# Decoder on eight cores: first steps of samples 2 and 3 in the memory of the raw weights, own buffers for input 1 and for the rope of the keys, a new order of all steps, 14 instead of 16 identity products

**Profile.** How to read it: one execution, slowest core, us unless ns; L and a number is a source line. 1 busy time by engine, 2 the same in 40 slices (tenths; PEclk the granted TensorE clock), 3 DMA queues, 4 the chain that set the end, 5 groups by cost and what they waited for, 6 DMA issues and landing times.

```text
span 619.0 us, 22358 instructions; the slowest of 8 cores (612.6 to 619.0 us)
## 1 busy us (share of the span) xinstructions
PE 581.0 (94%) x10088; PEld 339.5 (55%) x10088; DVE 407.6 (66%) x744; ACT 388.8 (63%) x689; POOL 117.5 (19%) x251
## 2 busy tenths in 40 slices
...
## 3 DMA queue, kind: packets, MB, share of 16 engines
...
## 4 chain that ended last, share of the span: by engine, by line
PE 80%; DVE 6%; ACT 6%; DMA 3%; SPq 2%; issue 2%; POOL 1%; DVEq 0%; POOLq 0%; ACTq 0%
PE banks L1366 43%; PE banks L1360 37%; ACT probs L1002 2%; DMA node_t<-in_units 2%; DVE neg_max L1258 2%; DMA row_out<-in_bout 1%; ACT late_scores L1042 1%; SPq L746 1%; PE banks L1501 1%; DMA out_y<-x_tok 1%; DVE context_t L1293 1%; SPq L743 0%; ACT k_heads L942 0%; POOL x_tok L809 0%; DVE node_t L1344 0%
## 5 line engine op out<-in xcount | busy, mean ns | idle before, releaser
L1002 ACT ACTIVATE probs<-banks 128x1024 f32<-128x1024 f32 (+1 forms) x160 | 145.4, 938 | 37.1 <-PE banks L1360 35.9
L840 POOL TENSOR_TENSOR neg_max<-neg_max 128x8 f32<-128x8 f32 (+1 forms) x144 | 36.0, 251 | 353.0 <-DVE neg_max L1258 315.8
L1258 DVE TENSOR_REDUCE neg_max<-banks 128x4 f32<-128x1024 f32 x64 | 78.1, 1222 | 35.3 <-PE banks L1360 35.2
L1042 ACT ACTIVATE late_scores<-banks 128x1024 f32<-128x1024 f32 x64 | 65.5, 1023 | 44.7 <-PE banks L1360 43.3
L1360 PE MATMUL banks<-k_heads,q_heads 32*128 32x256 f32 (+1 forms) x1152 | 81.4, 397 | 7.0 <-ACT k_heads L942 2.9
L1360 PE MATMUL banks<-q_heads,k_heads 32*128 32x256 f32 (+1 forms) x1152 | 83.5, 398 | 4.1 <-DVE context_t L1272 1.3
L1258 DVE TENSOR_REDUCE neg_max<-late_scores 128x4 f32<-128x1024 f32 x64 | 77.5, 1212 | 6.2 <-ACT late_scores L1042 6.0
L1360 PEld LDWEIGHTS banks<-k_heads,q_heads 32*128 32x128 f32 x1152 | 52.9, 188 | 34.8 <-issue 18.9
L1360 PEld LDWEIGHTS banks<-q_heads,k_heads 32*128 32x128 f32 (+1 forms) x1152 | 51.5, 179 | 34.5 <-issue 15.2
L1304 DVE TENSOR_TENSOR n_tok<-probs 128x512 f32<-128x512 f32 x48 | 33.1, 689 | 34.4 <-ACT probs L1002 22.2
L1360 PE MATMUL banks<-probs,v_full 128*32 128x256 f32 x768 | 50.7, 382 | 0.1
...
## 6 DMA issues: line engine op xcount, KB each, us to landing
...
```

The costliest lines, as they stand in the source:

```text
L840: done(pool.tensor_tensor(max_columns(s, j, g, n), max_columns(s, j, g, n - 1), upper_columns(s, j, g, n - 1), ALU.subtract), "max_split", ...
L1002: done(act.activation(probs_of(b, j, g, p)[0:rows, :, 0:kt, :] .rearrange("p c k t -> p c (k t)"), psum[0:rows, b0:b0 + 2, 0:kt * T], ACT. ...
L1042: done(act.activation(late_scores[s][:, :, :], psum[:, b0:b0 + 2, :], ACT.Copy), "late_kept", a)
L1258: last = dve.reduce_max(maxima, scores.rearrange("p c (q t) -> p c q t", q=QT), AX_X, negate=True)
```

**Old kernel.**

| what | before |
|---|---|
| time, median of 3 | 619.51 us (618.65 to 620.31) |
| the profiled execution, its own time | 620.83 us |
| its span by the profile (slowest core) | 619.0 us |
| spans of the 8 cores | 612.6 to 619.0 us |
| mean granted TensorE clock of the slowest core | 0.983 |
| TensorE busy | 581.0 us (94%) |
| VectorE, ScalarE, GpSimd busy | 407.6, 388.8, 117.5 us |
| the chain of waits that ended last | TensorE 80%, VectorE 6%, ScalarE 6%, DMA 3% |

**Computes.**

```python
def reference(x, ctx_1024, ...):
    def _L0_attn_ref(x, Wqkv, bqkv, Wout, bout):
        ...
        q = _apply_rope(q, cos, sin)
        k = _apply_rope(k, cos, sin)
        attn = jax.nn.softmax(jnp.einsum('bhqd,bhkd->bhqk', q, k) / scale, axis=-1)
        ...
    def _L0_ffn_ref(inputs, ew, act_w, We, be, Wq, Wk, Wv, Wo, ln_g, ln_b):
        ...
        for c in range(NUM_NOD):
            nsrc = min(c + 1, MAX_PREV)
            snode = c - nsrc
            ...
            q = ew[c, 0] * (nodes[in_q] @ We[eq] + be[eq])
            k = ew[c, 1] * (nodes[in_k] @ We[ek] + be[ek])
            v = ew[c, 2] * (nodes[in_v] @ We[ev] + be[ev])
            o = _mha(q, k, v, Wq[c], Wk[c], Wv[c], Wo[c])
            nodes[c] = act_w[c] * o + q
            ...
        return _layernorm(out, ln_g, ln_b)
    x = x + _L0_attn_ref(_layernorm(x, axis=-1), L0_attn_Wqkv, ...)
    x = x + _L0_xattn_ref(_layernorm(x, axis=-1), ctx_1024, ...)
    x = x + _L0_ffn_ref(_layernorm(x, axis=-1), ...)
    return x
```

**Modification.** Samples 2 and 3 now start in memory of their own: once the raw weights of self- and cross-attention have been taken over into the form in which the products read them, their places hold the normalized input, the three parts of the queries' rope (`w_qkv`) and input 3 (`w_x`). Input 1 is loaded straight into `x_tok[1]`; the keys' rope has the buffers `key_in` and `key_turned`, shared by all samples, and its cosine product moves from GpSimd to VectorE. The whole of ORDER is new (the same 1777 steps in another order, with other banks); of it the start and the place where samples 2 and 3 begin are shown. In TensorE's own order, of 596 steps, the first transposes of sample 2 move from place 295 to 256, those of sample 3 from 316 to 290.

```diff
@@ ORDER @@
-LOADX0 LW0 LT0 LW2 LW3 LT1 LNS0.0 CL0 LNP0.0 WP0 LNN0.0 SG0 TR0.0@1+16 RB0@6 TRE0.0 Q0.0@1 RE0 XB0.0 QB0.0 K0.0@2 QI0.0 LOADX1
-LW1 QX0.0 QC0.0 QS0.0 KI0.0 LU0 RB1@7 LOADC1 QA0.0 V0.0@5 LU1 WP1 LOADC0 KC0.0 LU3 LU2 KX0.0 WS0 K1.1@0 KS0.0 VE0.0 WS1
-K0.1@1 KA0.0 LNS1.0 KH0.0 LU5 LW6 RE1 LNP1.0 KI0.1 S0.0.0@42 KI1.1 LU4 LNN1.0 SM0.0.0 MX0.0.0.0 TR1.0@7 TRE1.0 S0.0.1@02
-MX0.0.0.1 WS3 Q1.0@7 MX0.0.1.0 SM0.0.1 NM0.0.0 LU7 QB1.0 WS5 MX0.0.1.1 S0.0.2@02 QI1.0 LU9 NM0.0.1 K1.0@6 SM0.0.2
-...
-PV0.7.0@0 NR1.6.1 EX0.7.1.0 OB1.6.0@1 EX0.7.1.1 OB1.6.1 PS0.7.0 NE1.6 PV0.7.1@6 RC0.7.0 PA0.7.1.0 Q1.7@2 PA0.7.1.1
-NR0.7.0 QB1.7 PS0.7.1 QH1.7.0 OB0.7.0 RC0.7.1 LNN2.0 S1.7.0@04 NR0.7.1 TR2.0@3 SM1.7.0 MX1.7.0.0 RB2@6 QH1.7.1 MX1.7.0.1
-TRE2.0 OB0.7.1 S1.7.1@24 RE2 NM1.7.0 FA0 Q2.0@6 SM1.7.1 LNS0.7 MT1.7.0@7 QB2.0 MR1.7.0 FC0 LNP0.7 ST1.7.0@40 QI2.0
-MX1.7.1.1 QC2.0 QX2.0 V1.7@6 EX1.7.0.1 MX1.7.1.0 QS2.0 EX1.7.0.0 K2.0@7 FN0.0 VE1.7 FN0.1 NM1.7.1 STORE0.0 PA1.7.0.1
-STORE0.1 QA2.0 K2.1@6 KI2.0 PA1.7.0.0 MT1.7.1@1 PV1.7.0@3 MR1.7.1 KX2.0 KC2.0 PS1.7.0 ST1.7.1@04 RC1.7.0 XB2.0 KI2.1
-NR1.7.0 OA1.7@7 EX1.7.1.0 KS2.0 LOADX3 EX1.7.1.1 KA2.0 OB1.7.0 PA1.7.1.1 KH2.0 PV1.7.1@6 PA1.7.1.0 LNS3.0 S2.0.0@40
-PS1.7.1 LNP3.0 SM2.0.0 MX2.0.0.0 S2.0.1@20 LNN3.0 MX2.0.0.1 TR3.0@4 TRE3.0 MX2.0.1.0 NM2.0.0 SM2.0.1 Q3.0@4 RC1.7.1
-QB3.0 MX2.0.1.1 S2.0.2@02 QI3.0 NR1.7.1 NM2.0.1 QC3.0 MT2.0.0@4 SM2.0.2 K3.0@5 QX3.0 MX2.0.2.0 MR2.0.0 QS3.0 KI3.0
-ST2.0.0@20 QA3.0 KX3.0 KC3.0 V2.0@6 EX2.0.0.0 MX2.0.2.1 EX2.0.0.1 KS3.0 OB1.7.1 VE2.0 KA3.0 S2.0.3@02 FA1 KH3.0
-...
+LOADX0 LW0 LOADX1 LT0 CL0 LNS0.0 LW2 LNP0.0 LW1 LNN0.0 WP0 TR0.0@0+14 TRE0.0 LNS1.0 LU1 Q0.0@6 LU3 LW3 QB0.0 LNP1.0 SG0
+K0.0@3 QI0.0 LNN1.0 LT1 QX0.0 QC0.0 TR1.0@2 LU0 KI0.0 QS0.0 LOADC0 V0.0@5 TRE1.0 KX0.0 LOADC1 KC0.0 KS0.0 RB0@2 WS1
+Q1.0@4 LU5 KA0.0 V1.0@3 QA0.0 KH0.0 RE0 VE0.0 S0.0.0@60 VE1.0 QB1.0 SM0.0.0 MX0.0.0.0 WS3 S0.0.1@20 MX0.0.0.1 K1.0@5 LU7
+MX0.0.1.0 SM0.0.1 NM0.0.0 QI1.0 WP1 RB1@3 KI1.0 QC1.0 S0.0.2@60 WS0 MX0.0.1.1 K0.1@2 LU4 MX0.0.2.0 SM0.0.2 NM0.0.1
+...
+EE0.6.0 NR1.5.0 EE0.6.1 Q0.6@7 PS1.5.1 OB1.5.0@3 RC1.5.1 QB0.6 NR1.5.1 K2.1@6 QH0.6.0 OB1.5.1 S0.6.0@04 NE1.5 OA1.6@3
+SM0.6.0 MX0.6.0.0 QH0.6.1 MX0.6.0.1 S0.6.1@40 EE1.6.1 EE1.6.0 NM0.6.0 Q1.6@7 SM0.6.1 MX0.6.1.0 QB1.6 KI2.1 MX0.6.1.1
+NB4@6 QH1.6.0 QH1.6.1 MT0.6.0@5 S1.6.0@20 NBE4 MR0.6.0 EB1.6 ST0.6.0@46 SM1.6.0 MX1.6.0.0 NM0.6.1 EB0.6 TR2.0@1
+EX0.6.0.0 MX1.6.0.1 K1.7@3 EX0.6.0.1 PA0.6.0.0 NM1.6.0 TRE2.0 PA0.6.0.1 MT0.6.1@5 PV0.6.0@0 MR0.6.1 ST0.6.1@64 PS0.6.0
+EX0.6.1.0 Q2.0@1 RC0.6.0 K0.7@2 EX0.6.1.1 NR0.6.0 PA0.6.1.1 QB2.0 PA0.6.1.0 PV0.6.1@0 QI2.0 PS0.6.1 QX2.0 K2.0@5 RC0.6.1
+KH0.7 NR0.6.1 OB0.6.0@1 KI2.0 MT1.6.0@6 OB0.6.1 KX2.0 MR1.6.0 KH1.7 KS2.0 S1.6.1@64 NE0.6 ST1.6.0@02 SM1.6.1 QS2.0
+MX1.6.1.0 Q0.7@5 EX1.6.0.0 QB0.7 EX1.6.0.1 V1.6@6 QH0.7.1 PA1.6.0.1 QH0.7.0 MX1.6.1.1 S0.7.1@04 VE1.6 PA1.6.0.0 NM1.6.1
+S0.7.0@62 SM0.7.1 MX0.7.1.0 V0.7@4 MX0.7.1.1 MX0.7.0.0 SM0.7.0 NM0.7.1 MT1.6.1@5 QC2.0 PV1.6.0@1 MR1.6.1 MX0.7.0.1 VE0.7
+PS1.6.0 ST1.6.1@64 RC1.6.0 NM0.7.0 NR1.6.0 MT0.7.0@0 EX1.6.1.1 MT0.7.1@3 OA0.7@2 LNN3.0 MR0.7.1 MR0.7.0 KC2.0 EX1.6.1.0
+ST0.7.0@04 KA2.0 PA1.6.1.0 PA1.6.1.1 PV1.6.1@3 EX0.7.0.1 PS1.6.1 EX0.7.0.0 ST0.7.1@64 RC1.6.1 TR3.0@0 NR1.6.1 KH2.0
+RB2@1 PA0.7.0.1 TRE3.0 PV0.7.0@3 PA0.7.0.0 EX0.7.1.0 K3.0@0 RE2 EX0.7.1.1 QA2.0 S2.0.0@46 KI3.0 KX3.0 PS0.7.0 SM2.0.0
+OB1.6.0@0 MX2.0.0.0 RC0.7.0 Q3.0@1 PA0.7.1.1 S2.0.1@46 MX2.0.0.1 OB1.6.1 MX2.0.1.0 SM2.0.1 NM2.0.0 KS3.0 QB3.0 NE1.6
+S2.0.2@46 PA0.7.1.0 QI3.0 MX2.0.1.1 Q1.7@1 MX2.0.2.0 PV0.7.1@0 SM2.0.2 NM2.0.1 PS0.7.1 NR0.7.0 MT2.0.0@4 QB1.7 MR2.0.0
+MX2.0.2.1 ST2.0.0@46 QH1.7.1 RC0.7.1 QH1.7.0 V2.0@3 NR0.7.1 EX2.0.0.1 S1.7.0@60 OB0.7.0 SM1.7.0 MX1.7.0.0 OB0.7.1 VE2.0
+EX2.0.0.0 S2.0.3@60 FA0 MX1.7.0.1 ST2.0.1@24 SM2.0.3 MX2.0.3.0 NM1.7.0 PV2.0.0@1 EX2.0.1.0 NM2.0.2 MX2.0.3.1 MT1.7.0@0
+EX2.0.1.1 S1.7.1@26 KC3.0 NM2.0.3 PV2.0.1 SM1.7.1 MX1.7.1.0 V3.0@4 MR1.7.0 CM2.0.0 KA3.0 CG2.0.0 ST1.7.0@26 VE3.0
+MX1.7.1.1 RC2.0.0 MT2.0.1@1 V1.7@0 MR2.0.1 LNS0.7 EX1.7.0.1 NM1.7.1 EX1.7.0.0 QX3.0 LNP0.7 MT1.7.1@1 ST2.0.2@46 FC0
+MR1.7.1 VE1.7 QS3.0 NR2.0.0 ST1.7.1@20 EX2.0.2.0 PA1.7.0.1 QC3.0 EX2.0.2.1 EX1.7.1.0 ST2.0.3@46 KH3.0 QA3.0 PV1.7.0@3
+FN0.0 PA1.7.0.0 STORE0.0 EX2.0.3.0 FN0.1 PS1.7.0 EX1.7.1.1 STORE0.1 PV2.0.2@2 PA1.7.1.1 S3.0.0@04 EX2.0.3.1 PA1.7.1.0
+...
@@ -449,8 +449,10 @@
             t.add("h_kept", a)
         elif k in ("QI", "KI"):
             t.add("rope_in_kept", a)
-        elif k in ("QC", "KC"):
+        elif k == "QC":
             t.add("rope_cos", a)
+        elif k == "KC":
+            t.add("keys_cos", a)
         elif k in ("QX", "KX"):
             t.add("rope_turned", a)
         elif k in ("QS", "KS"):
@@ -624,6 +626,8 @@
         assert [len(copies) for copies in table_loads] == HEAD_COPIES
 
         x_next = sb("x_next", [P, QT, D])
+        key_in = sb("key_in", [P, KC, T])
+        key_turned = sb("key_turned", [P, KC, T])
         x_tok = [sb(f"x_tok{s}", [P, QT, D]) for s in range(SLOTS)]
         n_tok = [sb(f"n_tok{s}", [P, QT, D]) for s in range(SLOTS)]
         h_t = [sb(f"h_t{s}", [P, KC, T]) for s in range(SLOTS)]
@@ -648,14 +652,25 @@
             return t[:, :, :].rearrange("p a b -> p (a b)").rearrange("p (a b) -> p a b", a=KC)
 
         even_sums, turned_sums, inverses = n_tok, v_full, pair_sums
-        rope_in = n_tok
-        rope_c = pair_sums
-        rope_s = [halves(v_full[s]) for s in range(SLOTS)]
         c_t = [sb(f"c_t{s}", [P, KC, TC]) for s in range(SLOTS)]
 
         unit_t = [node_t[n % SLOTS][:, 2 * (n // SLOTS):2 * (n // SLOTS) + 2, :, :] for n in range(UNIT_PLACES)]
         n_out = [node_t[s][:, 1, :, :].rearrange("p k t -> p (k t)").rearrange("p (q d) -> p q d", q=QT)
                  for s in range(SLOTS)]
+
+        def input_of(b):
+
+            return x_tok[1] if b == 1 else w_x[:, 1, :, :] if b == 3 else x_next
+
+        def normed_of(b, j):
+
+            return w_x[:, 0, :, :] if j == SELF and b >= SLOTS else n_tok[b % SLOTS]
+
+        def query_rope(b):
+
+            if b >= SLOTS:
+                return [w_qkv[:, n, 0:2 * D].rearrange("p (k t) -> p k t", k=KC) for n in (0, 1, 0)]
+            return halves(n_tok[b % SLOTS]), halves(v_full[b % SLOTS]), pair_sums[b % SLOTS][:, :, :]
 
         def reached(a, name, *keys):
 
@@ -760,11 +775,15 @@
                     dst, src = dst[:, KC * D:], src[:, KC * D:]
                 sp.dma_start(dst, src).then_inc(sem[f"unit_loaded{n % UNIT_PLACES}"], 16)
             elif k == "LOADX":
-                if b:
-
-                    if unmet(sp, "bias_added", count := reached(a, "bias_added", ("XB", b - 1, SELF))):
+                if b == 2:
+
+                    if unmet(sp, "bias_added", count := reached(a, "bias_added", ("XB", 0, SELF))):
                         sp.wait_ge(sem["bias_added"], count)
-                sp.dma_start(x_next[:, :, :], x[b].rearrange("(q p) d -> p q d", p=P)
+                if b == 3:
+
+                    if unmet(sp, "dealt_back", count := reached(a, "dealt_back", ("WP", 1))):
+                        sp.wait_ge(sem["dealt_back"], count)
+                sp.dma_start(input_of(b)[:, :, :], x[b].rearrange("(q p) d -> p q d", p=P)
                              ).then_inc(sem[f"x_loaded{s}"], 16)
             elif k == "LOADC":
                 if b >= SLOTS:
@@ -806,19 +825,20 @@
                     if unmet(pool, f"stored{s}", count := reached(a, f"stored{s}", *[("STORE", b - SLOTS,
                              q) for q in range(QT)])):
                         pool.wait_ge(sem[f"stored{s}"], count)
-                done(pool.tensor_tensor(x_tok[s][:, :, :], (x_next if j == SELF else x_tok[s])[:, :, :],
+                done(pool.tensor_tensor(x_tok[s][:, :, :], (input_of(b) if j == SELF else x_tok[s])[:, :, :],
                                         row_out[:, j:j + 1, :].to_broadcast([P, QT, D]), ALU.add), "bias_added", a)
-            elif k in ("QC", "KC"):
-                if unmet(pool, "rope_in_kept", count := reached(a, "rope_in_kept", (k[0] + "I", b, SELF))):
+            elif k == "QC":
+                if unmet(pool, "rope_in_kept", count := reached(a, "rope_in_kept", ("QI", b, SELF))):
                     pool.wait_ge(sem["rope_in_kept"], count)
                 if b < SLOTS:
                     if unmet(pool, "tables_loaded0", count := reached(a, "tables_loaded0", ("LT", 0))):
                         pool.wait_ge(sem["tables_loaded0"], count)
-                if k == "KC":
-
-                    if unmet(pool, "rope_sum", count := reached(a, "rope_sum", ("QA", b, SELF))):
-                        pool.wait_ge(sem["rope_sum"], count)
-                done(pool.tensor_tensor(rope_c[s][:, :, :], halves(rope_in[s]),
+                if b >= SLOTS:
+
+                    if unmet(pool, "rope_turned", count := reached(a, "rope_turned", ("QX", b, SELF))):
+                        pool.wait_ge(sem["rope_turned"], count)
+                whole, _, by_cosine = query_rope(b)
```

(80 more changed lines are left out.)

163 lines of the change are left out of this document (94 added, 69 removed).

**After the run.** Run time stayed within half a per cent, up by 0.36%.

| what | before | changed |
|---|---|---|
| time, median of 19 | 619.49 us (618.17 to 622.46) | 622.29 us (620.87 to 623.89) |
| ratio | | 1.0036, 95% interval 1.0019 to 1.0053 |
| span of the profiled core | 619.0 us | 619.9 us |
| its mean granted clock | 0.983 | 0.949 |
| TensorE busy, idle | 581.0, 38.0 us | 597.1, 22.8 us |

A forecast was written before the change was run, and what follows sets the result against it. The prediction took TensorE to bound the kernel, with time to gain only where it waits or runs at a low clock. 619.5 - 6 (start) - 6 (middle) = 607.5 us, other terms 0; range 600 to 616.

The forecast's parts named there:

- The start gains 6 us: Start of the kernel: sample 0's query and key projections go ahead of the bias product; first scores about 23, not 29.70 us.
- Two identity products fewer cost nothing: Identity products: the two fewer run while TensorE would wait for input; estimate 0.
- The middle gains 6 of 12.5 us: 320 to 400 us: sample 2 starts 39 TensorE steps earlier, overlapping full stages; 6 us of 12.5 us idle gained.
- idle time from 400 us to the end: End of the kernel: nothing changes there; estimate 0.
- The other side: Full stages: crowded ScalarE and VectorE stall TensorE 8 us, late fused weights 6 us; about 621.5 us; slower 0.06.

**Why the prediction was wrong.**

The forecast was 607.5 us, 12 us faster, in a range of 600 to 616 us; the kernel took 622.29 us, 0.4% slower than the 619.49 us before.

**The main cause.** With the new start TensorE's granted clock stands at 0.81 of full speed from about 14.5 to 173.1 us on most cores. In 21 executions of the changed kernel, cores that lost their clock took 618.8 us (median) and cores of the same executions that kept it 594.9 us: 24 us, which is all that the new order had won and a little more. The rows agree: 32 records of the same product take 2.31 us at 0.81 and 1.94 us at 1.00, a factor of 1.19, so by estimate the 159 us there hold the work of 134 us, and 25 us are lost.

**What calls it.** The old order had the small product of the output bias in front of the query and key products; on the slowest core it waited 4.43 us there for its load, the clock fell to the 0.50 level (1.2 GHz), and the query and key products started at that level, as on six other cores of the eight. In the new order the identity products, multiplied while TensorE waits for its input, are followed within 0.85 us after the transposes by the 64 records of query and key products, all at full clock (3.66 us). Moving only the bias product and the two steps that use its result behind them in the old order, on one chip, made 14 of 16 pairs of neighbouring cores lose their clock, where the kernel before lost 7 of 28. On the same chip the new order with the bias product put back in front lost 0 of 16 and took 604.44 us, and the new order without the 14 identity products lost 2 of 16 and took 599.99 us; the kernel before took 642.59 us there, and 620 and 622 us in the two of its seven executions in which all pairs kept their clock. Pair by pair, over the traces of all these kernels: where both cores ran the 64 records at full clock, 11 of 11 pairs lost it; where only one did, 2 of 2 kept it; where neither did, 15 of 19 kept it.

So in every trace kept the 0.81 followed when both cores of a pair started in this way, but it is not the only way to it. On another chip, whose kernel before already lost 19 of 28 pairs, the new order without identity products started low and still lost 19 of 24; with the bias product in front it lost 7 of 24, but as one lost pair sets the time its median was 627.21 us against 622.98 us. Which chips give way, why a low start was not enough on one of them, and why 17 of 84 pairs of the changed kernel kept their clock stays open. So does how much of it is due to the identity products alone: the changed kernel with them was not run on these two chips.

**Point by point.**

- *The start gains 6 us, first scores at about 23 us.* Right for the waits: the scores start at 23.15 us, and TensorE's idle time in the first 30 us falls from 12.9 to 5.8 us. With the clock held (no identity products) 780 records are done by 60 us instead of 640 (the identity products not counted), which at the pace of some 18 a microsecond is about 8 us, an estimate. But this is also the step that failed. Putting the query and key products ahead of the bias product was costed by the wait that it takes away; the sum has no term for the clock that the work behind them is granted, and so takes it to stay at the 1.00 of the kernel before. It was 0.81 for 159 us, and that term measured 24 us, twice the whole gain that was forecast.
- *Two identity products fewer cost nothing, since all run while TensorE would wait.* Nothing tests this by itself: no run differs by these two alone. They too were costed by the time they fill and not by the clock at which they hand over: without any, the 64 records behind them took 6.48 us instead of 3.66 us.
- *The middle gains 6 of 12.5 us.* Right for the stretch it named: idle time from 320 to 400 us falls to 0.2 + 1.7 + 4.3 = 6.2 us, 6.3 us less; most of what is left (4.3 us) lies between 360 and 400 us, in short waits for ScalarE and VectorE. Too small for the rest: idle time from 400 us to the end, forecast as no change, falls by 1.3 us more, and 5.38 us of work that the old order did at the 0.50 level between 404 and 410 us run at full clock, some 2.7 us. With 8 us at the start this makes some 18 of the 21 us by which the kernel without identity products beats the kernel before where both keep their clock.
- *The other side: early steps crowd ScalarE and VectorE, and loads come late.* Neither happened. From 60 to 300 us TensorE idles 1.1 us, against 1.6 us before. The range was set by rivals in waits alone; none was in the clock, though the kernel before showed a mean clock of 0.84 from 15 to 30 us. It was read only as a cost to be removed.

The Trainium skill, "TensorE: Matmul & The Clock Gate", Part 1, describes this third level: a peak-current limiter that passes 13 of 16 clock pulses (0.8125, 1.95 GHz), acts on a whole die and holds while the load lasts. The level agrees with the 0.81 of the traces. The rest differs, and the measurement decides: pairs of cores fell alone (in one execution cores 0, 1, 4 and 5 had a mean of 0.95, and cores 2, 3, 6 and 7 of 0.996 or more), and at 173.1 us the clock came back although TensorE was 33.00 us of 33 busy before and 45.80 of 46 after. The page budgets 1.95 GHz for sustained dense work on all cores; the kernel before runs from 60 to 300 us at 1.00, with TensorE busy for 238.43 of 240 us.
